# Two graph layers for eight batches: a head laid out anew, and the second norm's variance split by batch

**Profiler page.** The page is one execution under the profiler, slowest core; times in us unless marked ns, Lnnn a source line. Parts: engine busy times, 40 slices in busy tenths (PEclk is TensorE's granted clock), DMA queues, the critical chain, the costliest instruction groups (busy, mean ns, idle before and its releaser), DMA issues.

```text
span 177.3 us, 4496 instructions
## 1 busy us (share of the span) xinstructions
PE 128.8 (73%) x1588; PEld 83.4 (47%) x1588; DVE 127.1 (72%) x593; ACT 78.6 (44%) x218; POOL 119.1 (67%) x255
## 2 busy tenths in 40 slices
PE   0016700098829396999999899599999999978980
PEld 0015600075203185536945754595488469426450
DVE  1456999219991359999899999998986942983424
ACT  3400344615004863317925771783366166139240
POOL 3413598904998783589999899989897485485200
PEclk9999999999965858579999999969996999999999
DMA  4999999992002994005995997997199602002026
GB/s 146 407 352 390 427 418 416 427 415 117 2 2 52 423 427 168 4 0 172 420 419 180 384 423 280 372 370 320 24 364 396 287 25 97 4 0 118 0 118 237
DMA packets 8005, 42.55 MB, mean 240 GB/s; under 512 B 1296, under 2 KB 1680, under 8 KB 3888
## 3 DMA queue, kind: packets, MB, share of 16 engines
q1 hardware_dynamic: 6048, 37.88, 53.8%
q10 hardware_dynamic: 1872, 4.27, 6.2%
q0 software_dynamic: 64, 0.13, 0.2%
HBM read 38.08 MB, written 4.19 MB: 239 GB/s over the span
## 4 chain that ended last, share of the span: by engine, by line
POOL 31%; PE 11%; DVE 9%; issue 5%; ACT 4%; DMA 2%; ACTq 0%; POOLq 0%; DVEq 0%
POOL rs_sb L231 6%; POOL xb_sb L245 5%; PE GT L633 4%; POOL lo_sb L251 4%; PE Y L643 4%; DVE x_sb L386 3%; POOL rs_sb L211 3%; ACT h_sb L477 2%; PE Q L604 2%; DMA out<-out_sb 2%; DVE st_sb L393 1%; POOL nb_sb L233 1%; DVE prod_sb L339 1%; POOL dv_sb L229 1%; POOL dv_sb L224 1%
## 5 line engine op out<-in xcount | busy, mean ns | idle before, releaser
L633 PE MATMUL GT<-adj_sb,hi_sb 128*128 128x512 bf16 x128 | 54.1, 423 | 3.8 <-POOL lo_sb L251 3.7
L633 PE MATMUL GT<-adj_sb,lo_sb 128*128 128x512 bf16 x128 | 53.8, 420 | 0.0
L477 ACT ACTIVATE h_sb<-x_sb,nb_sb,rs_sb 128x128 f32<-128x128 f32 x64 | 26.3, 483 | 22.4 <-POOL nb_sb L233 22.4
L339 DVE SCALAR_TENSOR_TENSOR prod_sb<-r_sb,wa_sb 128x128 f32<-128x128 f32 x128 | 32.9, 318 | 2.9 <-ACT r_sb L460 2.0
L460 ACT ACTIVATE r_sb<-x_sb,nm_sb 128x128 f32<-128x128 f32 x64 | 19.6, 388 | 12.4 <-DVE nm_sb L333 8.7
L386 DVE SCALAR_TENSOR_TENSOR x_sb<-ssb_sb,q_sb,xb_sb 128x128 f32<-128x128 f32 x64 | 24.0, 436 | 0.3
L633 PEld LDWEIGHTS GT<-adj_sb,hi_sb 128*128 128x128 f16 x128 | 13.2, 103 | 23.1 <-issue 6.1
L245 POOL TENSOR_TENSOR xb_sb<-x_sb,bw_sb 128x512 f32<-128x512 f32 x16 | 22.1, 1393 | 2.7 <-DMA bw_sb<-bias_w 2.7
L251 POOL TENSOR_TENSOR lo_sb<-h_sb,hi_sb 128x512 f16<-128x512 f32 x16 | 18.8, 1176 | 4.8 <-ACT hi_sb L484 4.7
L643 PEld LDWEIGHTS Y<-w1t_sb,gt_sb 128*128 128x128 f32 x128 | 20.1, 224 | 3.7 <-ACT gt_sb L489 2.5
L643 PE MATMUL Y<-w1t_sb,gt_sb 128*128 128x128 f32 x128 | 20.0, 308 | 2.0 <-ACT gt_sb L489 2.0
(11 more groups left out here) (69 smaller groups left out, 168.8 us busy)
## 6 DMA issues: line engine op xcount, KB each, us to landing
adj_sb<-adj SPq DMA_DIRECT2D x32, 1024.0 KB, 10.6
x_sb<-x SPq DMA_DIRECT2D x8, 512.0 KB, 12.0
out<-out_sb ACTq DMA_DIRECT2D x7, 512.0 KB, 2.7
out<-out_sb ACTq DMA_DIRECT2D x2, 256.0 KB, 2.1
w0t_sb<-w0t ACTq DMA_DIRECT2D x1, 64.0 KB, 7.2
w_sb<-w POOLq DMA_DIRECT2D x1, 64.0 KB, 6.3
w1t_sb<-w1t POOLq DMA_DIRECT2D x1, 64.0 KB, 6.3
bw_sb<-bias_w SPq DMA_DIRECT2D x1, 64.0 KB, 13.4
```

The source lines that it names most:

```text
L339: ins = stt(prod_sb[:, u, :], r1_sb[b % X_RING][:, u, :], 1.0, wa_sb[:, i, :], ALU.mult, ALU.mult, accum_out=dots_sb[:, i, u:u + 1])
L477: ins = run(h2_sb[:, u, :], x1_sb[b % X1_RING][:, u, :], ACT.Relu, scale=rs2_sb[s][:, u:u + 1], bias=nb2_sb[s][:, u:u + 1])
L633: ins = mm(GT[:, h, :], part[b % RING][:, c, :], adj_hi[b % ADJ_RING][:, HT * h:HT * (h + 1), c, :], start=(c == 0 and part is hi_sb), sto ...
```

**Timings so far.**

- time, median of 3 (lowest to highest): 179.76 us (179.59 to 180.51)
- the profiled execution: time, span: 179.31 us, 177.3 us
- TensorE, matmuls busy: 128.8 us (73%)
- VectorE busy: 127.1 us (72%)
- GpSimd busy: 119.1 us (67%)
- ScalarE busy: 78.6 us (44%)
- mean DMA rate: 239 GB/s

**Task.**

```python
h  = relu(layernorm(x))
XW = h @ W
Z  = s_i[:, None] + s_j[None, :] + bias_a[None, :]   # s_i, s_j: XW times the two halves of a
den = exp(Z)
num = A @ den
att = where(num != 0, den / num, 0)
x   = x + A @ (att @ XW) + bias_W
h   = relu(layernorm(x))
g   = A @ (h @ W1.T) + bias1
out = x + where(g >= 0, g, prelu_a * g)
```

**Change tried.** Batches 0, 1 and 7 are "halved", 2 to 6 are "whole". In whole batches GpSimd computes the variance once for all eight tiles, after both halves of the moments (`variance2` without h). In halved batches VectorE computes sums, squares and the variance of each half (`moments2`), GpSimd takes only the power and the bias (`root2`), and VectorE subtracts lo (`lower_half`). The first two batches leave the loops and are written out in each engine's order: TensorE starts the first half of the product of batch 0 ahead of the row sums of batch 1, ScalarE normalises batch 1 ahead of the copy of GT of batch 0, and GpSimd sets the bias up after `add_bias(1, 1)`. The loops of the later batches get another order on all four engines: `dots(t + 1, 0)` after `g_parts(t)`, `column_weights(t + 1)` behind the statistics, both halves of lo a period earlier in ScalarE's and GpSimd's order. bias_W is loaded by ScalarE's queue, W and W1 a little later by GpSimd's. New semaphores and the split of `lo_ready` in two are left out below.

```diff

     def half(h):
         return slice(HT * h, HT * (h + 1))
+
+    shrink = H_SCALE ** -2.0
+    halved = (0, 1, B - 1)
+    whole = [b for b in range(B) if b not in halved]
+
+    def wholes(b):
+        return len([i for i in whole if i < b])
+
+    def halves(b):
+        return len([i for i in halved if i < b])

     with ExitStack() as ctx:
...
                 s = b % X_RING
                 pool.wait_ge(v1_step, 5 * b + 5)
                 tt(rs1_sb[s][:], v, root_sb[:], ALU.pow).then_inc(rs1_ready, 1)

-            def variance2(b, h):
-                s, n = b % RING, 8 * (2 * b + h)
-                st, t = st2_sb[s][:, half(h), :], half(h)
-                sm = sm2_sb[:, t, :]
-                df, sq, se, v, nm, ss = (dv2_sb[:, i, t] for i in range(6))
-                pool.wait_ge(st2_ready, 2 * b + h + 1)
+            def variance2(b):
+                s, n = b % RING, 8 * wholes(b)
+                st, sm = st2_sb[s], sm2_sb
+                df, sq, se, v, nm, ss = (dv2_sb[:, i, :] for i in range(6))
+                pool.wait_ge(st2_ready, 2 * b + 2)
                 tt(df, st[:, :, 1], st[:, :, 4], ALU.subtract).then_inc(v2_step, 1)
-                tt(sm, st[:, :, 1:3], st[:, :, 4:6], ALU.add).then_inc(v2_step, 1)
+                tt(sm[:], st[:, :, 1:3], st[:, :, 4:6], ALU.add).then_inc(v2_step, 1)
                 pool.wait_ge(v2_step, n + 1)
                 tt(sq, df, df, ALU.mult).then_inc(v2_step, 1)
...
                 pool.wait_ge(v2_step, n + 6)
                 tt(v, se, ss, ALU.add).then_inc(v2_step, 1)
                 pool.wait_ge(v2_step, n + 7)
-                tt(rs2_sb[s][:, t], v, root_sb[:, t], ALU.pow).then_inc(v2_step, 1)
+                tt(rs2_sb[s][:], v, root_sb[:], ALU.pow).then_inc(v2_step, 1)
                 pool.wait_ge(v2_step, n + 8)
-                tt(nb2_sb[s][:, t], nm, rs2_sb[s][:, t], ALU.mult).then_inc(nb2_ready, 1)
+                tt(nb2_sb[s][:], nm, rs2_sb[s][:], ALU.mult).then_inc(nb2_ready, 2)
+
+            def root2(b, h):
+                s, n, t = b % RING, 2 * halves(b) + h, half(h)
+                pool.wait_ge(m2_ready, n + 1)
+                tt(rs2_sb[s][:, t], mm2_sb[:, 4, t], root_sb[:, t], ALU.pow).then_inc(v2h_step, 1)
+                pool.wait_ge(v2h_step, n + 1)
+                tt(nb2_sb[s][:, t], mm2_sb[:, 5, t], rs2_sb[s][:, t], ALU.mult).then_inc(nb2_ready, 1)

             def e_parts(b):
...
                     pool.wait_ge(bias_step, 5 + i)
                 ts(nal_sb[:], al_sb[:], -1.0, 1.0, ALU.mult, ALU.mult).then_inc(nal_ready, 1)

-            pool.dma_start(w0_sb[:], w0).then_inc(weights_in, 16)
-            pool.dma_start(w1t_sb[:], w1t).then_inc(weights_in, 16)
             nc.gpsimd.memset(root_sb[:], -0.5).then_inc(root_ready, 1)
             pool.wait_ge(root_ready, 1)
             variance1(0)
+            pool.dma_start(w0_sb[:], w0).then_inc(weights_in, 16)
             e_parts(0)
+            pool.dma_start(w1t_sb[:], w1t).then_inc(weights_in, 16)
             pool.wait_ge(bw_in, 16)
+            pool.wait_ge(dots_done, 2)
             add_bias(0, 0)
             add_bias(0, 1)
             variance1(1)
+            root2(0, 0)
+            root2(0, 1)
+            e_parts(1)
             add_bias(1, 0)
-            for t in range(B + 1):
-                if 2 <= t:
-                    at(variance1, t + 2)
-                    at(e_parts, t + 1)
-                at(lower_part, t - 1, 1)
-                at(variance2, t, 0)
-                if t < 2:
-                    at(variance2, t, 1)
-                    at(e_parts, t + 1)
+            add_bias(1, 1)
+            set_up_bias()
+            variance1(2)
+            root2(1, 0)
+            root2(1, 1)
+            e_parts(2)
+            variance1(3)
+            add_bias(2, 0)
+            add_bias(2, 1)
+            for t in range(2, B):
+                if t > 2:
+                    at(variance1, t + 1)
+                    at(add_bias, t + 1, 0)
+                    at(lower_part, t - 1, 0)
                     at(add_bias, t + 1, 1)
-                    at(lower_part, t, 0)
-                    at(variance1, t + 2)
-                    at(add_bias, t + 2, 0)
-                    if t == 0:
-                        set_up_bias()
+                    at(lower_part, t - 1, 1)
                 else:
+                    at(add_bias, t + 1, 0)
                     at(add_bias, t + 1, 1)
-                    at(add_bias, t + 2, 0)
-                    at(variance2, t, 1)
-                    at(lower_part, t, 0)
+                at(e_parts, t + 1)
+                if t in whole:
+                    variance2(t)
+                else:
+                    root2(t, 0)
+                    root2(t, 1)

         @block.vector
...
                 dve.wait_ge(dots_done, 2 * b + 2)
                 tt(sj_sb[:], dots_sb[:, 1, :], rs1_sb[b % X_RING][:], ALU.mult).then_inc(sj_ready, 1)
                 dve.wait_ge(sj_ready, 2 * b + 1)
+                if b == 0:
+                    dve.wait_ge(ba_in, 16)
                 tt(s_sb[:, 1, :], sj_sb[:], ba_sb[:], ALU.add).then_inc(sj_ready, 1)

...
                     ins = nc.vector.bn_stats(st2_sb[b % RING][:, u, :], x1_sb[b % X1_RING][:, u, :])
                 ins.then_inc(st2_ready, 1)

+            def moments2(b, h):
+                s, n, t = b % RING, 5 * (2 * halves(b) + h), half(h)
+                st, sm = st2_sb[s][:, t, :], ms2_sb[:, t, :]
+                df, sq, vv, v, nm = (mm2_sb[:, i, t] for i in (0, 1, 2, 4, 5))
+                since(dve, v2h_step, 2 * (halves(b) - 1) + h + 1)
+                since(dve, nb2_ready, 2 * halved[halves(b) - 1] + h + 1 if halves(b) else 0)
+                dve.wait_ge(st2_ready, 2 * b + h + 1)
+                tt(sm, st[:, :, 1:3], st[:, :, 4:6], ALU.add).then_inc(m2_step, 1)
+                tt(df, st[:, :, 1], st[:, :, 4], ALU.subtract).then_inc(m2_step, 1)
+                dve.wait_ge(m2_step, n + 1)
+                nc.vector.tensor_scalar(nm, sm[:, :, 0], -0.5, None, ALU.mult).then_inc(m2_step, 1)
+                nc.vector.tensor_scalar(vv, sm[:, :, 1], shrink, P * EPS * shrink, ALU.mult, ALU.add).then_inc(m2_step, 1)
+                dve.wait_ge(m2_step, n + 2)
+                stt(sq, df, P / 4.0 * shrink, df, ALU.mult, ALU.mult).then_inc(m2_step, 1)
+                dve.wait_ge(m2_step, n + 5)
+                tt(v, sq, vv, ALU.add).then_inc(m2_ready, 1)
+
+            def lower_half(b, h):
+                s = b % RING
+                dve.wait_ge(hi_ready, 2 * b + h + 1)
+                tt(lo_sb[s][:, half(h), :], h2_sb[:, half(h), :], hi_sb[s][:, half(h), :], ALU.subtract).then_inc(lo_vector, 1)
+
             def finish(b, h):
                 s = b % RING
...
                     since(dve, out_stored[s], 16 * (b // RING))
                 stt(out_sb[s][:, half(h), :], y[:, half(h), :], 0.0, px_sb[:, half(h), :], ALU.max, ALU.add).then_inc(out_ready, 1)

-            def attend(b):
+            def attend_halved(b):
                 add_attention(b, 0)
                 stats2(b, 0)
+                moments2(b, 0)
                 add_attention(b, 1)
                 stats2(b, 1)
+                moments2(b, 1)

             set_up()
             stats1(0)
             dots(0, 1)
             column_exponents(0)
             column_weights(0)
-            for t in range(B + 2):
-                if 2 <= t:
-                    at(stats1, t + 2)
+            for b in range(2):
+                g_parts(b)
+                stats1(b + 1)
+                attend_halved(b)
+                dots(b + 1, 0)
+                row_exponents(b + 1)
+                lower_half(b, 0)
+                dots(b + 1, 1)
+                column_exponents(b + 1)
+                column_weights(b + 1)
+                lower_half(b, 1)
+            stats1(3)
+            for t in range(2, B + 2):
                 at(g_parts, t)
-                if t < 2:
-                    at(stats1, t + 1)
-                    at(attend, t)
-                    at(dots, t + 1, 0)
-                    at(row_exponents, t + 1)
-                    at(dots, t + 1, 1)
-                    at(column_exponents, t + 1)
-                    at(column_weights, t + 1)
-                    if t == 1:
-                        at(stats1, t + 2)
-                        at(dots, t + 2, 0)
+                at(dots, t + 1, 0)
+                at(row_exponents, t + 1)
+                if t in whole:
+                    add_attention(t, 0)
+                    stats2(t, 0)
+                    add_attention(t, 1)
+                    stats2(t, 1)
                 else:
-                    at(row_exponents, t + 1)
-                    at(dots, t + 1, 1)
-                    at(column_exponents, t + 1)
-                    at(add_attention, t, 0)
-                    at(column_weights, t + 1)
-                    at(stats2, t, 0)
-                    at(add_attention, t, 1)
-                    at(dots, t + 2, 0)
```

(156 more changed lines are left out.)

**Forecast.** The prediction took waits for batch 0's product to bound the head and GpSimd's chain the middle. Gains of 8 (head), 1.5 (middle) and 0.5 us (tail), 10 us off 179.76, gave 170.0 us, range 165.0 to 177.0.

**Effect.** The kernel now needs 1.2% more time.

The changed kernel takes 181.96 us (181.50 to 182.31), the kernel before 179.68 us (179.59 to 180.51): a ratio of 1.0115, interval 1.0077 to 1.0153. It is slower by about 1%; 170 us was forecast.

What follows compares the result with a forecast made beforehand.

Steps and rivals of the forecast that it cites:

- Head: First batches: lo of batch 0 on VectorE, earlier product and batch 1 normalisation win 8 of ScalarE's 10.9 us wait.
- The moments on VectorE: Head: twice six small operations now on VectorE, estimated at 1.2 us each time, counted against the 10.9 us.
- Middle: Later batches: VectorE instead of GpSimd sets the period, 15.6 for 15.93 us; 1.5 us won over five periods.
- VectorE's share of before: Middle: VectorE busy 14.72 of 15 us, applied to the 15.93 us period to give 15.6 us.
- VectorE's contention with GpSimd: A shorter share of this contention could give more gain; no size was put on it.
- Whole variance: Middle, GpSimd: two half variances of about 3.6 us become one of some 4.2 us, relieving about 3 us a batch.
- Tail: End of the kernel: half a microsecond won from the moments.
- The way to the other side: Middle: late column weights make TensorE wait 2 us in each of five periods, giving 181 us; slower had chance 0.08.

**Why the prediction was wrong.**

The main cause: the new order of the middle batches lets all four of GpSimd's large passes hold VectorE, which is the engine that sets the period. One period went from 15.93 to 18.03 us, of which the passes hold VectorE for 4.0 us (3.1 us on eight dot products and 0.9 us on a product behind them), about twice as long as before. The middle lost 8.84 us and took most of the head's 10.25 us back. With the passes alone cut to a quarter, so that part of the computation is left out, the dots fell from 4.85 to 2.05 us, the period to 15.4 to 16.6 us, the middle from 87.38 to 79.05 us (78.54 us before), and the kernel from 181.96 to 174.73 us. The tail took another 4.51 us; with only the last batch's lo put behind the finish the changed kernel took 177.51 us, below the 180.32 us of before on the same chip.

- **Head, 8 us forecast: right, it gave 10.25 us** (9.17 us by the end of the finish of batch 0). The normalisation of batch 1 came at 45.32 instead of 56.11 us. The moments on VectorE, put at 1.2 us a half, took 0.70 us (24.16 to 24.86 us).
- **Middle, a gain of 1.5 us forecast: wrong, it lost 8.84 us.** The step that failed took VectorE's share of before, 14.72 of 15 us, as its work, and so 15.6 us as the period that VectorE would set in a new order too; it named VectorE's contention with GpSimd only as a chance of more gain. That share is work plus time held by GpSimd. By an estimate from the rows, the same operations at the length that they have undisturbed take about 14.0 us: 18.03 us less 3.1 us on the dots and 0.9 us on the product behind them. Before, the same four passes held VectorE for only about 1.9 us (15.93 - 14.0), for part of them ran beside operations that are not held. In the trace of the kernel before, a bias pair by GpSimd from 95.76 to 98.74 us (first row) met the next four of VectorE's operations; the last two rows are what the two passes over lo held:

```profile
95.76 2.98 POOL L245 TENSOR_TENSOR xb_sb<-x_sb,bw_sb 128x512 f32<-128x512 f32 x2
```

```profile
95.78 0.69 DVE L406 SCALAR_TENSOR_TENSOR out_sb<-Y,px_sb 128x512 f32<-128x512 f32 x1
96.39 1.21 DVE L401 SCALAR_TENSOR_TENSOR px_sb<-neg_sb,nal_sb,x_sb 128x512 f32<-128x512 f32 x1
97.63 0.69 DVE L406 SCALAR_TENSOR_TENSOR out_sb<-Y,px_sb 128x512 f32<-128x512 f32 x1
98.23 1.64 DVE L330 BATCH_NORM_STATS2 st_sb<-x_sb 128x6 f32<-128x128 f32 x8
...
101.85 1.25 DVE L339 SCALAR_TENSOR_TENSOR prod_sb<-r_sb,wa_sb 128x128 f32<-128x128 f32 x1
...
106.46 2.07 DVE L386 SCALAR_TENSOR_TENSOR x_sb<-ssb_sb,q_sb,xb_sb 128x128 f32<-128x128 f32 x4
```

  `px_sb`, which reads two tiles of the on-chip memory, takes 1.21 instead of 0.74 us, a dot 1.25 instead of 0.28 us, and the second half of the attention's sums 2.07 instead of 1.12 us. Together that is 2.4 us; with the sums of one period earlier, which took 1.60 us, it is 1.9 us, as in the estimate. `out_sb`, whose other input is Y in PSUM (the memory that TensorE writes), and the statistics, with one input, keep their 0.69 and 1.64 us. The Trainium skill's page "SBUF — State Buffer", section "Who interferes with whom", states this rule: a VectorE instruction with two inputs in SBUF, the on-chip memory, contends with a GpSimd instruction that reads SBUF, whichever comes second is blocked until the first has ended, and one with at most one SBUF input, outside VectorE's two-port modes, does not contend. The rows here agree: 0.28 becomes 1.25 us with two such inputs, and 0.69 us stays 0.69 us with one.
- **Whole variance, one computation for eight tiles in place of two halves, as the means to that gain (about 3 us of GpSimd's time a batch, 0.3 us of the period): no gain.** The forecast counted two halves of 3.6 us; in the trace before, the second took 2.7 us (98.70 to 101.42 us). GpSimd's busy time fell from 14.64 to 12.34 us a period, but GpSimd no longer stood in the chain; with the halves back the kernel took 180.02 to 182.67 us, 1.0056 of before against the changed kernel's 1.0115, which these runs can't tell apart.
- **Tail, half a microsecond of gain forecast: wrong, it lost 4.51 us.** The moments were counted, the place of lo in VectorE's order was not: the finish of batch 5 stood behind a lo that waited for ScalarE, TensorE waited 3.15 us, and the mean granted clock of the 15 us behind it was 0.77 of full speed (1.00 with lo behind the finish).
- **The way to the other side, 181 us by TensorE waiting for late column weights: the right time by another mechanism.** That loop is there: with the passes cut to a quarter the chain runs through the column weights, TensorE and Q in 15.4 us. But in the changed kernel's periods of 18.03 us VectorE never waited, so TensorE's wait was slack. That the time came near 181 us is chance.

What stays open: an order that keeps all the work and the head and brings the period back to 16 us. With VectorE's old order alone the kernel took 219.63 us, since ScalarE's exponential now follows a copy of the product; with the statistics alone moved beside the passes, 181.76 us. Open too is what the new order costs apart from the passes: with the passes cut to a quarter its middle took 79.05 us, and the kernel before was not measured that way.

**What to carry to other kernels.**

A busy share near 100% can hold time in which the engine is held by another: lay the timelines of VectorE and GpSimd side by side, and count which operations begin beside a GpSimd pass and read two tiles of the on-chip memory, before a share is taken for a floor. A new order is a new pairing of the engines, and a gain in one stretch pays only as far as the next stretch's engine has room. Where an operation that waits for another engine is put into a full queue, look at what stands behind it, in the last batch too.

**What the runs showed of the hardware.**

While GpSimd reads and adds 512 columns (1.2 to 1.35 us), a VectorE operation that reads two tiles of the on-chip memory and begins beside that pass lasts at least to its end: 1.24 to 1.38 us for a dot of 0.28 us, 1.05 us for a product of eight columns that otherwise takes 0.17 us. Passes that follow one another closely let through about one such operation each (three passes from 112.48 to 116.22 us held three dots, with the statistics moved). Operations with one such input were not held: eight statistics took 1.65 us beside a pass and 1.64 us elsewhere.
